# A four-layer transformer block on one core: fixed expert regions, placement in two halves, tiles found by a table

## The chip, the cores and the metric

The kernel runs on one core of a Trainium2 chip. Its time is the device time of one execution in microseconds (us); the figure compared is the median over the runs of a kernel. The engines are PE (TensorE), ACT (ScalarE), DVE (VectorE), POOL (GpSimd) and SP (SyncE, which issues nearly all plain DMAs); each runs its own instruction stream in order, and they meet through semaphores.

## The reference, cut to what matters

Four layers, each `x = x + attention(norm(x)) + ffn(norm(x))`, on 8 sequences of 256 tokens (2048 tokens) of width 128, float32. The reference numbers the layers 0 to 3; the text below calls them layers one to four. The change touches the routed experts of layers three and four:

```python
# layer three (L2_ffn): one expert of 8 for each token
indices_s = jnp.argmax(gates, axis=1); scores = jnp.max(gates, axis=1)
for e in range(8):
    mask = (indices_s == e)[:, None]
    out = out + mask * (gelu(x @ w1[e] + b1[e]) @ w2[e] + b2[e])
out = out * scores[:, None]
# layer four (L3_ffn): two experts of 8 for each token
top_logits, sel = jax.lax.top_k(xt @ w_gate, 2); probs = softmax(top_logits)
y = einsum(silu(xt @ w1[e]) * (xt @ w3[e]), w2[e])      # for each e
out = sum_k probs[:, k] * y[sel[:, k]]
```

## The kernel before, in words

Activations lie feature-major in SBUF (`x`, `xn`: 128 x 2048). In the layers with experts each token is turned token-major, and its row is written ("scattered") by indirect DMAs on POOL into a DRAM table `xg`, sorted by expert, 128 tokens a DMA. The rows then come back in tiles of 128, go through the expert's matrices and are scattered to `yg`. Layer three always runs 24 tiles and layer four 39, whatever the draw: each expert's rows begin at a multiple of 128 in a compact table of 27 or 42 tiles, so the start of an expert depends on how many tokens all experts before it hold. The tables are cleared once, at the start of the program.

The routing of layers 0, 2 and 3 (in code numbers) is `r_pe_tokens`, `r_act` and `r_dve`: PE makes the token rows and the 8 logits of three token tiles at a time (`t0` to `t5`), DVE copies the logits (L619), ACT the rows (L551). DVE then works on all 2048 tokens at once, in tensors of 128 x 128 (16 token tiles by 8 experts) or 128 x 16: the best expert (L626 to L630, twice in layer four), the bf16 choices `selb` (L634, L640), then it waits for PE's counting matmuls (L529, L530), and makes the running counts (L646 to L649), the expert starts (L675 to L682), the slots (L686 to L689), in layer four the two weights (L692 to L696), and last the experts' table `etab` (L699 to L710), from which loops read the expert of each tile. `scatter` (L731) waits for these: 16 indirect DMAs in layer three, 32 in layer four and 32 in layer one.

The order of work is written out by hand, engine by engine.

- Start: SP loads inputs and weights, clears `xg` of layer one, loads `w0` and `w1`, then issues 23 clears of the other two tables (`clear`, L2705). Then it waits for layer one's scatter, loads its rows (L946), and stores expert outputs `yg0` in five pieces as they are made (L949); POOL gathers them (L742) when all five are in.
- Layer three: `r_dve(2)`, then `p2_dve` (the projections' bf16 parts; L2163 is its last line), then the loop. SP stores parts (L2197), and loads packed parts of one sequence with six DMAs (`pack`, L2204) and three tiles a sequence (`load`, L2208). In the stream of turn `b` SP issues load 3b+3, then `pack(b+1)` once the last scores of sequence b-1 (`S{b-1}_7`) are done, then loads 3b+4 and 3b+5. The first three tiles are loaded by POOL (L2271) after the scatter. PE turns a tile (L2293), runs the first and second expert matmuls (L2301, L2310) between the attention's scores (L2324) and values (L2343); DVE `fetch`es weights and rows (L2468 to L2474).
- Layer four: `r_dve(3)`, projections (L2577, L2574), attention, and, while POOL still scatters, nothing more to do. Then `x3_sync` loads tiles (L1193, four buffers), PE turns three tiles (L1210) before it starts the first expert matmuls (L1216), DVE fetches (L1258 to L1262), POOL scatters the results (L1201).

The expert number of a tile comes into an engine's registers by `experts_of` (L1180): a register load and register arithmetic.

## Time and profile before

| | us |
|---|---|
| median of 3 runs | 839.84 |
| lowest, highest | 834.29, 840.74 |
| the profiled execution | 838.6 |
| its span, first to last instruction | 836.8 |

Busy shares of the span: PE 87%, PE weight loads 54%, DVE 51%, ACT 38%, POOL 25%. Mean granted TensorE clock 0.948 of full speed. HBM read 52.89 MB, written 26.12 MB.

Shares are averages over stages with different limits, so the trace is read stage by stage. Layer one runs to about 200 us, layer two to 498, layer three to 676, layer four to the end. In a row, the number in brackets is the idle time of that engine just before, and what ended it; "issue" means nothing that the profile shows. SPq, DVEq and PEldq are sequencer or queue work, not counted as busy.

### The profile page before, as it was taken

How to read it: one execution, taken by the hardware profiler on the slowest of the kernel's cores; microseconds unless marked ns; L12 is line 12 of the kernel's file. 1: busy time of each engine (PE TensorE's matmuls, PEld its weight loads, DVE VectorE, ACT ScalarE, POOL GpSimd, SP SyncE). 2: the span in 40 equal slices, each digit the busy share in tenths (PEclk: the TensorE clock that was granted, in tenths of full speed). 3: DMA queues.
4: the chain of work that ended last, by engine and by line, in shares of the span. 5: the costliest groups of instructions: out<-in, count | busy, mean ns of one | idle time of the engine just before them, and what ended most of it. 6: DMA issues, size and time to landing. Idle time of an engine off the chain costs nothing.

```text
span 836.8 us, 12583 instructions
## 1 busy us (share of the span) xinstructions
PE 732.0 (87%) x4447; PEld 448.3 (54%) x4447; DVE 430.6 (51%) x1095; ACT 322.0 (38%) x659; POOL 211.1 (25%) x249
## 2 busy tenths in 40 slices
PE   5999899897899999999999988969999968609993
PEld 2443676343344444554677645747777636509992
DVE  3777453345421211443688623826766666607883
ACT  5342334434532333313566655432323564402220
POOL 0275000774200000001000001632232202754552
PEclk9999999998999999999999987979999999859996
DMA  9997001152035220003363017685667000112224
GB/s 348 424 214 157 7 26 38 45 47 10 22 74 106 51 57 13 25 15 70 63 112 61 4 51 327 173 191 101 129 119 125 27 26 6 56 54 59 79 72 156
DMA packets 83725, 78.26 MB, mean 94 GB/s; under 512 B 8482, under 2 KB 78011, under 8 KB 82769
## 3 DMA queue, kind: packets, MB, share of 16 engines
q1 hardware_dynamic: 77968, 67.51, 32.7%
q0 software_dynamic: 5696, 9.96, 5.5%
q8 instruction: 36, 0.59, 0.3%
q14 instruction: 25, 0.20, 0.1%
HBM read 52.89 MB, written 26.12 MB: 94 GB/s over the span
## 4 chain that ended last, share of the span: by engine, by line
PE 66%; DMA 8%; ACT 6%; DVE 6%; issue 5%; POOL 4%; SPq 4%; DVEq 1%; POOLq 0%; ACTq 0%
PE ps L1574 13%; DMA work<-xg 6%; SPq L2204 4%; PE ps L1216 3%; PE ps L869 3%; POOL xg L731 3%; PE ps L884 3%; PE ps L885 3%; PE ps L1683 2%; PE ps L995 2%; PE ps L981 2%; PE ps L983 2%; PE ps L539 2%; PE ps L1610 2%; PE ps L1658 2%
## 5 line engine op out<-in xcount | busy, mean ns | idle before, releaser
L1574 PE MATMUL ps<-work,wb 128*128 128x512 f32 x256 | 112.3, 593 | 0.0
L731 POOL DMA_INDIRECT xg<-work,slots x80 | 82.8, 1035 | 79.3 <-DVE work L655 32.2
L1574 PEld LDWEIGHTS ps<-work,wb 128*128 128x128 f32 x256 | 47.7, 190 | 55.9 <-issue 55.8
L1799 ACT ACTIVATE work<-ps,cols 128x512 f32<-128x512 f32 x32 | 22.0, 687 | 94.3 <-PE ps L1574 94.3
L2417 ACT ACTIVATE work<-ps,work 128x128 f32<-128x128 f32 x96 | 27.4, 369 | 77.2 <-PE ps L2301 77.2
L742 POOL DMA_INDIRECT work<-yg,slots x32 | 32.3, 1010 | 79.6 <-DMA yg<-work 70.1
L2492 DVE TENSOR_TENSOR work<-ps,wb 128x512 f32<-128x512 f32 x64 | 42.0, 683 | 11.5 <-PE ps L2324 11.3
L1216 PE MATMUL ps<-work 128*128 128x128 f32 x312 | 45.5, 292 | 2.0 <-DVE work L1262 1.5
L1201 POOL DMA_INDIRECT yg<-work x39 | 38.0, 973 | 36.1 <-DVE work L1278 20.3
L1834 ACT ACTIVATE work<-ps 128x1024 f32<-128x1024 f32 x32 | 32.8, 1023 | 34.5 <-PE ps L1658 34.3
L2765 POOL MEMSET work<- 11x4096 bf16 x1 | 3.5, 3504 | 161.4 <-ACT work L1363 161.4
L2276 POOL DMA_INDIRECT yg<-work,wb x24 | 23.7, 986 | 80.7 <-DVE work L2483 80.7
L1216 PEld LDWEIGHTS ps<-work 128*128 128x128 f32 x312 | 39.7, 200 | 6.3 <-DVE work L1262 5.2
L1249 ACT ACTIVATE work<-ps 128x256 f32<-128x256 f32 x39 | 15.0, 384 | 72.1 <-PE ps L1216 72.1
L1862 DVE SCALAR_TENSOR_TENSOR work<-ps,cols,work 128x512 f32<-128x512 f32 x16 | 11.7, 749 | 60.2 <-ACT work L1788 46.3
L1888 DVE TENSOR_REDUCE work<-ps 128x2 f32<-128x512 f32 x64 | 41.0, 683 | 0.0
L1883 DVE TENSOR_REDUCE work<-ps 128x4 f32<-128x512 f32 x32 | 22.2, 693 | 32.3 <-PE ps L1631 32.2
L898 ACT ACTIVATE work<-ps 128x512 f32<-128x512 f32 x32 | 19.0, 596 | 45.8 <-PE ps L884 45.8
L884 PE MATMUL ps<-xn,wa 128*128 128x512 f32 x64 | 33.5, 605 | 1.9 <-DVE work L907 1.4
L885 PE MATMUL ps<-xn,wa 128*128 128x512 f32 x64 | 33.6, 607 | 0.0
L1258 DVE COPY work<-wa 128x512 f32 x39 | 17.6, 451 | 28.0 <-PE ps L1210 25.4
L1210 PE MATMUL ps<-tabs,work 128*128 128x128 f32 x39 | 11.3, 291 | 23.4 <-DMA work<-xg 23.4
(339 smaller groups left out, 1629.2 us busy)
## 6 DMA issues: line engine op xcount, KB each, us to landing
wa<-in_w SPq DMA_DIRECT2D x1, 7680.0 KB, 22.0
wa<-in_w SPq DMA_DIRECT2D x1, 6144.0 KB, 19.1
work<-parts_k SPq DMA_DIRECT2D x30, 192.0 KB
work<-parts_r SPq DMA_DIRECT2D x24, 192.0 KB
wa<-parts_q SPq DMA_DIRECT2D x18, 192.0 KB
wa<-parts_k SPq DMA_DIRECT2D x18, 192.0 KB
parts_k<-work SPq DMA_DIRECT2D x24, 128.0 KB, 2.4
wb<-in_w SPq DMA_DIRECT2D x1, 2816.0 KB, 26.4
```

The lines of the kernel that those rows point to most:

```text
L731: eng.indirect_dma_start(xg[L], bass.IndirectOffsetOnAxis(ap=slots[:, k, t:t + 1], axis=0), rows, None, bounds_check=SLOTS[L] - 1, oob_is_ ...
L742: eng.indirect_dma_start(GOT[0][:, k * N + t * P:k * N + (t + 1) * P], None, yg[0], bass.IndirectOffsetOnAxis(ap=slots[:, k, t:t + 1], axi ...
L884: eng.matmul(bank(n % 2), sf_w[SF_COL[n]][0], tile(xn, i), start=True, stop=True).then_inc(st.sem, 1)
L885: eng.matmul(bank(2 + n % 2), sf_w[SF_COL[n]][1], tile(xn, i), start=True, stop=True).then_inc(st.sem, 1)
L1201: eng.indirect_dma_start(yg[3], bass.IndirectOffsetOnAxis(ap=x_to[3][k], axis=0), x_out[3][k], None, bounds_check=2 * N - 1, oob_is_err=Fa ...
L1216: mm = eng.matmul(ps[:, G3_BANK[m % 3], n * P:(n + 1) * P], x_w[3][m % 3][:, n * P:(n + 1) * P], x_T[3][m % 3], start=True, stop=True)
L1574: mm = eng.matmul(bank(H_BANK[o]), tern[nm][:, k * 512 + o * P:k * 512 + (o + 1) * P], src[k], start=(k == 0), stop=(k == 3))
L1834: eng.activation(pt0[u % 2].rearrange("p (j c q) -> p c j q", j=4, c=2), ps[:, 3:5, :].rearrange("p c (j q) -> p c j q", j=4), ACT.Exp)\
L1888: eng.tensor_reduce(nmx[b % 2][:, at:at + 5:4], ps[:, n, :].rearrange("p (h k) -> p h k", h=2), AX_X, ALU.max, negate=True).then_inc(st.se ...
L2204: eng.dma_start(pk2[b % 2][rows, m], src[:, :, :, b * SEQ:(b + 1) * SEQ] .rearrange("j d h t -> (j d) h t")).then_inc(packed2[b % 2], 16)
L2417: a = eng.activation(x_h[2][m % 3][:, n * P:(n + 1) * P], ps[:, F2_BANK[m % 2], n * P:(n + 1) * P], ACT.Gelu, bias=x_b1[m % 3][:, n:n + 1])
L2492: eng.tensor_tensor(aT[g % 3], bank(S2_BANK[g % 2]), decay[:, n % 4 * T:(n % 4 + 1) * T], ALU.mult)\
```

## The change

- Each expert has a region of 2048 rows in `xg2` and `xg3`, which grow from 27 and 42 tiles to 129 tiles of 128 rows each (`ROW_TILES`; the last one stays zero). A token's slot needs only its expert's region and the count so far, not the totals of all experts.
- So tokens are placed in two halves of 8 token tiles: `r_half(L, eng, h)` with 64-wide tensors; half 1 adds half 0's totals ("base"). `scatter` starts half 0 before half 1 is placed. The groups of PE's token tiles become 3, 3, 2, 3, 3, 2, and the sixth group goes to PSUM bank 0 instead of 5, the counts having bank 5 for themselves.
- `r_tiles` makes a table `rtab` (the row of each tile) beside `etab`. It runs after `p2_dve` in layer three and after the attention in layer four.
- Every load of a tile now reads its row from `rtab` into a register (`tile_rows`).
- The clears become four DMAs a table with rows of 3 x 129 or 3 x 130 floats from one zero row, and move on SP from before the wait for layer one's scatter to behind the loads of its rows (`ef0_sync`).

```diff
-        SLOTS = {0: E * CAP, 2: (NTILES[2] + 3) * P, 3: (NTILES[3] + 3) * P}
+        SLOTS = {0: E * CAP, 2: ROW_TILES * P, 3: ROW_TILES * P}
...
+        CLEAR = [(0, 11), (11, 22), (22, 33), (33, 43)]
...
+        TOKEN_BANK = {0: [0, 1, 2, 3, 4, 5], 2: [0, 1, 2, 3, 4, 0], 3: [0, 1, 2, 3, 4, 0]}
...
+        def r_pe_half(L, eng, h):
+            st, dv = s[f"r{L}_pe"], s[f"r{L}_dve"]
+            n, half = P // 2, selb[:, h * (P // 2):(h + 1) * (P // 2)]
+            eng.wait_ge(dv.sem, dv.at(f"sel_{h}"))
+            eng.matmul(ps[:, COUNT_BANK, 2 * h * n:(2 * h + 1) * n], upto, half, start=True, stop=True)
+            eng.matmul(ps[:, COUNT_BANK, (2 * h + 1) * n:(2 * h + 2) * n], onesb, half, start=True, stop=True)\
+               .then_inc(st.sem, 1)
...
+            first = tab("first_row")
+            if h:
+                first = ex[:, 3, :]
+                did(eng.tensor_tensor(first, tab("first_row"), total(0), ALU.add), "base")
+            place(1)
...
+        def r_tiles(L, eng):
...
+            did(eng.tensor_tensor(ctmp, of_tile(end[0:1, :]), tab("tiles", 1).rearrange("p (t o) -> p t o", o=1)
+                                  .broadcast_to([1, MAX_TILES, E]), ALU.is_le), "cmp")
+            did(eng.tensor_reduce(exps, ctmp, AX_X, ALU.add), "cnt")
+            did(eng.tensor_tensor(ctmp, ctmp, of_tile(room[0:1, :]), ALU.mult), "rm")
+            did(eng.tensor_reduce(row, ctmp, AX_X, ALU.add), "rs")
...
+            did(eng.tensor_copy(rtab[:, :], row), "rtab")
...
+        def tile_rows(L, eng, m):
+
+            row = eng.value_load(rtab[0:1, m:m + 1], min_val=0, max_val=ROW_TILES - 1)
+            return xg[L][bass.ds(row * P, P), :]
...
         def scatter(L, eng):
...
+            for h in range(2):
+                eng.wait_ge(ac.sem, ac.at(f"c{3 * h + 2}"))
+                for k in range(CH[L]):
+                    eng.wait_ge(dv.sem, dv.at(f"g{k + 1}_{h}"))
+                    if L == 3:
+                        eng.wait_ge(dv.sem, dv.at(f"w{k + 1}t_{h}"))
+                    for t in range(h * HALF, (h + 1) * HALF):
...
@@ ef0_sync
                 eng.dma_start(chunk0_sb(xin0, c), chunk0(xg[0], c)).then_inc(xg0_loaded, 16)
+            clear(2, eng)
+            clear(3, eng)
             for c in range(NCH0):
                 eng.wait_ge(ac.sem, ac.at(f"out{c}"))
@@ x3_sync
+            eng.wait_ge(s["r3_dve"].sem, s["r3_dve"].at("rtab"))
             eng.wait_ge(scattered[3], 16 * NTOK * CH[3])
             for m in range(M3):
+                rows = tile_rows(3, eng, m)
                 if m >= 4:
                     eng.wait_ge(rd.sem, rd.at(f"r{m - 4}"))
-                eng.dma_start(x_in[3][m % 4], xg[3][m * P:(m + 1) * P, :]).then_inc(x3_loaded[m % 4], 16)
+                eng.dma_start(x_in[3][m % 4], rows).then_inc(x3_loaded[m % 4], 16)
@@ l2_pool
             values(0)
+            eng.wait_ge(s["r2_dve"].sem, s["r2_dve"].at("rtab"))
+            rows = [tile_rows(2, eng, k) for k in range(3)]
             eng.wait_ge(scattered[2], 16 * NTOK)
@@ l2_dve
-            r_dve(2, eng)
+            r_half(2, eng, 0)
+            r_half(2, eng, 1)
             p2_dve(eng)
+            r_tiles(2, eng)
@@ l3_pe
             for n, nm in enumerate(U3):
-                if n == 8:
-                    r_pe_counts(3, eng, COUNT_BANK)
+                if n == 3:
+                    r_pe_half(3, eng, 0)
                 p3_pe(eng, nm)
+            r_pe_half(3, eng, 1)
```

The instruction order of POOL in layer three, from the scatter to the first tiles, before (tabs<-work are the values' copies, work<-xg the three tiles):

```order
L731 DMA xg<-work,slots 3456x129 [waits zeroed2,r2_dve,r2_act,c2_pool0]
L731 DMA xg<-work,slots 3456x129 x15
L2264 COPY tabs<-work 128x16x8 [waits p2_act]
L2264 COPY tabs<-work 128x16x8
L2271 DMA work<-xg 128x129 [waits scattered2]
L2271 DMA work<-xg 128x129 x2
```

and of the change:

```order
L867 DMA xg<-work,slots 16512x129 [waits r2_act,r2_dve,zeroed2,c2_pool0]
L867 DMA xg<-work,slots 16512x129 x7
L867 DMA xg<-work,slots 16512x129 [waits r2_dve,r2_act]
L867 DMA xg<-work,slots 16512x129 x7
L2406 COPY tabs<-work 128x16x8 [waits p2_act]
L2406 COPY tabs<-work 128x16x8
L837 TENSOR_LOAD rtab [waits r2_dve]
L837 ISA x2
L837 TENSOR_LOAD rtab
L837 ISA x2
```

The scatter is cut in two, and three register reads, behind a wait for DVE's table, stand ahead of the first tile's load.

DVE in layer three, end of `p2_dve` to the loop's first register load, before:

```order
L2157 TENSOR_TENSOR wb<-ps,wb 128x512 [waits p2_pe] x2
L2163 SCALAR_TENSOR_TENSOR mats<-ps,tabs 128x512 [waits p2_pe]
L2163 SCALAR_TENSOR_TENSOR tabs<-ps,tabs 128x512 [waits p2_pe]
L1180 TENSOR_LOAD etab [waits parts2_out3,parts2_out2,ld_w23,parts2_out1,parts2_out0]
L1180 ISA x2
```

and of the change, up to the table `rtab`:

```order
L2305 SCALAR_TENSOR_TENSOR tabs<-ps,tabs 128x512 [waits p2_pe]
L811 TENSOR_TENSOR ex<-work 128x8
L812 TENSOR_TENSOR work<-tabs,ex 128x128 [waits r2_dve]
L815 TENSOR_REDUCE ex<-work 128x8 [waits r2_dve]
L816 SCALAR_TENSOR_TENSOR ex<-one,ex 128x8 [waits r2_dve]
L817 TENSOR_SCALAR ex<-ex 128x8 [waits r2_dve]
L818 TENSOR_TENSOR tile_ex<-ex,tabs 1x336 [waits r2_dve]
L820 TENSOR_REDUCE tile_ex<-tile_ex 1x42 [waits r2_dve]
L821 TENSOR_TENSOR tile_ex<-tile_ex,ex 1x336 [waits r2_dve]
L822 TENSOR_REDUCE tile_ex<-tile_ex 1x42 [waits r2_dve]
L824 TENSOR_SCALAR tile_ex<-tile_ex 1x42 [waits r2_dve]
L825 CAST rtab<-tile_ex 1x42 [waits r2_dve]
```

Twelve instructions (one of them, L823, not shown) now stand between the last projection work and the table for which POOL waits; four more make `etab`.

SP in layer four, from the copies of layer three's results to the first tiles, before:

```order
L2242 DMA wa<-yg 128x512 x4
L1193 DMA work<-xg 128x130 [waits scattered3]
```

and of the change:

```order
L2384 DMA wa<-yg 128x512 x3
L837 TENSOR_LOAD rtab [waits scattered3,r3_dve]
L837 ISA x2
L1333 ISA
L1333 DMA work<-xg 128x130
L837 TENSOR_LOAD rtab
L837 ISA x2
```

Each of the 39 loads gets a register load and three register instructions ahead of it, the first of them behind the scatter.

## Rows read from the trace of the kernel before

**Rows 1.** Timeline of SP in layer one: start us, us, queue, line, operation, count.
```profile
20.74 46.34 SPq L2705 DMA_DIRECT2D xg<-work  x23
78.22 2.56 SPq L946 DMA_DIRECT2D work<-xg  x5
```
**Rows 2.** Timeline of POOL (scatter, gather) and PE in layer one.
```profile
33.75 1.12 POOL L731 DMA_INDIRECT xg<-work,slots  x1 [32.23 <-DVE work L655]
...
76.11 0.97 POOL L731 DMA_INDIRECT xg<-work,slots  x1 [0.31 <-issue]
147.22 1.04 POOL L742 DMA_INDIRECT work<-yg,slots  x1 [70.14 <-DMA yg<-work]
...
85.34 1.07 PE L958 MATMUL ps<-tabs,work 128*128 128x128 f32 x8 [2.55 <-issue]
```
**Rows 3.** Windows, layer one: busy times, then granted clock, DMA share, GB/s.
```profile
30.00:34.00 4.00, 3.89 (x10) 1.50 (x9) 3.69 (x14) 0.84 (x2) 0.25 (x1) 1.00 0.94 406
...
54.00:58.00 4.00, 4.00 (x11) 1.76 (x10) 3.96 (x8) 2.35 (x10) 3.09 (x4) 1.00 1.28 165
```
**Rows 4.** Timeline of layer three before its loop: DVE, POOL, PE.
```profile
526.35 0.17 DVE L689 CAST slots<-rk 128x16 uint32<-128x16 f32 x1
526.56 0.50 DVE L699 TENSOR_TENSOR tile_ex<-ex,tabs 1x336 f32<-1x336 f32 x1
...
552.23 0.69 DVE L2163 SCALAR_TENSOR_TENSOR tabs<-ps,tabs 128x512 f32<-128x512 f32 x1 [0.20 <-PE ps L2090]
...
527.42 1.06 POOL L731 DMA_INDIRECT xg<-work,slots  x1 [12.34 <-DVE tile_ex L699]
...
555.80 1.68 POOL L2271 DMA_DIRECT2D work<-xg  x3 [5.51 <-DMA xg<-work,slots]
...
558.05 0.48 PE L2293 MATMUL ps<-tabs,work 128*128 128x128 f32 x1 [4.36 <-DMA work<-xg]
```
**Rows 5.** Line L1180, register loads on PE's sequencer: ns min/median/max, first and last start.
```profile
L1180 PEldq TENSOR_LOAD <-etab x21: 297/302/495, 559.7 to 814.3; - x21
...
L1180 PEldq SEQ_ASSERT  x21: 24/24/24, 560.5 to 814.9; - x21
```
**Rows 6.** Timeline of layer three's loop, PE and SP, and a window of it.
```profile
568.45 0.33 PE L2293 MATMUL ps<-tabs,work 128*128 128x128 f32 x1 [0.94 <-DMA work<-xg]
...
562.28 8.06 SPq L2208 DMA_DIRECT2D work<-xg  x4
...
591.26 3.56 SPq L2208 DMA_DIRECT2D work<-xg  x3
...
592.00:596.00 4.00, 4.00 (x54) 3.21 (x55) 3.09 (x10) 1.39 (x6) 1.42 (x3) 1.00 0.94 160
```
**Rows 7.** Timeline of layer four up to the scatter: DVE and PE.
```profile
693.04 0.18 DVE L619 COPY work<-ps 128x24 f32<-128x24 f32 x1 [0.59 <-PE ps L539]
...
705.14 0.29 DVE L688 TENSOR_REDUCE rk<-work 128x16 f32<-128x128 f32 x1
...
706.37 0.40 DVE L696 COPY work<-rk 128x16 f32<-128x16 f32 x2
...
694.46 7.03 PE L2577 MATMUL ps<-xn,mats 128*128 128x512 f32 x16
```
**Rows 8.** Timeline of layer four: POOL's first scatter, SP's first loads, PE.
```profile
707.43 0.98 POOL L731 DMA_INDIRECT xg<-work,slots  x1 [11.30 <-DVE work L687]
...
749.49 15.27 SPq L1193 DMA_DIRECT2D work<-xg  x12
...
752.89 2.08 PE L1216 MATMUL ps<-work 128*128 128x128 f32 x8
```
**Rows 9.** Tiles `yg` and `xg`: ns min/median/max of one, first and last start.
```profile
L1201 POOL DMA_INDIRECT yg<-work x39: 969/970/1079, 759.9 to 821.1; - x39
...
L1193 SPq DMA_DIRECT2D work<-xg x39: 319/320/433, 749.5 to 808.9; - x39
...
DMA to landing us min/median/max: 1.8/6.5/28.4
```

More of the change, by code:

```diff
@@ L520, in build, with group @@
         wc = cols[:, COL_AT["gate2"][0]:COL_AT["gate2"][0] + E]
-        def group(g):
-            return range(3 * g, min(3 * g + 3, NTOK))
+        def group(L, g):
+            if L == 0:
+                return range(3 * g, min(3 * g + 3, NTOK))
+            a = HALF * (g // 3) + 3 * (g % 3)
+            return range(a, min(a + 3, HALF * (g // 3 + 1)))
+        TOKEN_BANK = {0: [0, 1, 2, 3, 4, 5], 2: [0, 1, 2, 3, 4, 0], 3: [0, 1, 2, 3, 4, 0]}
+        assert all(group(L, g)[-1] // 3 == g for L in (0,) for g in range(6))
         def r_pe_counts(L, eng, k):
```

327 lines of the change are left out of this document (203 added, 124 removed).

## The prediction

> **What bounds the kernel now.** PE is busy 87% of the span, but the change touches the stretches where PE is not the bound, so I read the waits for those stretches: the timeline of SP and POOL for layer one, of DVE, POOL and PE around layer three's scatter, the loop's windows with their DMA share, then the same for layer four.
>
> In layer one the reader sees POOL scatter from 33.75 to 77 us, SP load the rows at 78.22, and PE stand still for 2.55 us until 85.34 with those rows missing [rows 1, 2]. Before that the DMA engines are full with the 23 clears: share 1.28, 165 GB/s [rows 3].
>
> In layer three the first slots are ready at 526.52 and POOL starts 0.9 us later; its three tiles are loaded at 555.80, when the scatter has landed, and PE turns the first at 558.05, having idled 4.36 us [rows 4]. From there it is soon SP's loads that bound PE: the turn at 568.45 waited 0.94 us for a load issued at 562.28 behind a pack, and in the loop's pack phase the DMA engines are 0.94 busy [rows 6].
>
> In layer four POOL's scatter sets the end of the stage: it starts at 707.43, takes 32 steps of 0.98 plus 0.30 us, SP loads at 749.49, PE's expert matmuls start at 752.89 [rows 8]. The loop then runs at (821.1 - 759.9) / 38 = 1.61 us a tile [rows 9].
>
> **Layer one: the clears move.** With all steps at 1.277 us (0.97 and 0.31) POOL's last scatter would start at 33.75 + 31 x 1.277 = 73.3 instead of 76.11 [rows 2]. I put the extra 2.8 us down to the clears that filled the DMA engines, and they go. The loads start 2.8 us earlier; PE waited only 2.55 us, being busy until 82.79 (85.34 - 2.55), so the gain is 2.5 us. Bounds: 0 (the slow steps have another reason) and 2.55.
>
> What the move adds: two tables of 129 x 128 rows, 8.52 + 8.59 = 17.1 MB, in eight DMAs of about 1,400 pieces of 1,548 or 1,560 bytes, behind the loads, from about 78 us. Next on the same queue are the five `yg0` stores; POOL's gather waits for the last and starts at 147.22 [rows 2]. So the clears cost nothing if they drain by about 142 us on the new clock. At the 406 GB/s of the weight loads they take 42 us, at the 165 GB/s of the old clears (rows of 516 or 520 bytes, beside the scatter) 104 us [rows 3]. The new pieces are three times as long and nothing else moves then, so I take 50 us: drained near 128, cost 0. The other end is +40 us.
>
> **Layer three: scatter earlier, tiles later.** DVE's 128 x 128 operations take 0.29 us and 128 x 16 ones 0.17 [rows 4, 7], with some 0.035 between; I estimate 0.22 + 0.035 for 64 wide. Half 0's slots then come about 3.5 us earlier and POOL starts near 523.9. That alone could bring `L2271` forward by as much. But POOL now waits for `rtab` first. DVE's projection work ends at 552.92 [rows 4], bound by PE, and 0.5 us later in the change, since PE must wait for half 1's `selb` ahead of its fourth projection unit. Then twelve operations: four of 336 elements at 0.53 (L699: 0.50), two of 128 x 128 at 0.32, six small at 0.21: 4.0 us. `rtab` is ready at 557.4. Then three register reads on POOL. On PE's sequencer one runs from 559.7 to 560.52, 0.82 us, of which the load itself is 0.30 [rows 5]. On POOL none is shown: bounds 0.3 (the three overlap) and 1.2 (the longest load, 0.495, with as long a gap), I take 0.82, 2.5 us for three. Load issue at 559.9, plus the 2.25 us that stand between 555.80 and 558.05: PE turns the first tile at 562.2, 4.1 us late. Until 568.45 PE had 0.94 us of slack [rows 6], so 3.2 us go onto the path. Bounds +1.1 and +4.3.
>
> Each of the 21 later loads on SP gets such a read too. In the loop a load stands behind its pack: issued at 591.26, with DMA still 0.94 busy in 592 to 596 [rows 6]. An issue 0.8 us later still finds its turn in the queue, so I cost it at nothing. Without that cover it is 7 turns x 0.82 = 5.7 us. Half 0's and half 1's 31 operations of 64 replace 28 mostly 128 wide; DVE reaches `p2_dve` about 1.8 us earlier, which PE's unbroken stream there hides.
>
> The Trainium skill (DMA: Bandwidth & Descriptors, Queues, rings and completion order) says that on each DMA engine the descriptors of a ring are consumed in ring order. By that rule the cover holds, and 0.8 us of later issue costs nothing; if loads could pass a pack's data the 5.7 us would count. The row's 0.94 is what the sum goes by.
>
> **Layer four: the scatter.** Third logits copied at 693.2 [rows 7], 0.2 earlier with a group of two. Thirteen operations of half 0: 12 x 0.26 + 0.2 = 3.3, to 696.3. Three more logit copies, to 696.9; ACT's three row copies end about 1 us later. PE's third projection unit, in bank 0, now waits for them (PE had started at 694.46 and does one in 7.03/16 x 2 = 0.88), so the counts come near 699.1. Eight operations 2.1, five small ones (weights) 0.9: 702.1. The old chain ended at 706.57 (first half of the L696 row) and POOL started 0.86 later [rows 7, 8]; so now 703.0, a gain of 4.4. Half 1's choices take 3.4 us more, its counts wait for PE's last projection, near 707.5, and fifteen operations follow: 711.5. POOL has half 0's sixteen steps until 723.4: no gap. Attention is late by some 2 us and `r_tiles` adds 5, to about 736, while the scatter lands near 745: hidden. If that cover were gone, the loads would wait for `rtab`.
>
> After the scatter SP does read, issue, read, issue. PE turns three tiles before its first expert matmul, so three reads (2.5 us), two issues (0.8), a landing (1.8 at least, [rows 9]) and the turn (0.3) stand there: 5.4 us, against 752.89 - 749.49 = 3.4 before. Net -4.4 + 2.0 = -2.4. With a read at 0.3: -3.9. At 1.2: -1.3. In the loop a load costs SP 0.82 + 0.32 and some 0.2 of address work, 1.35 of 1.61 us, with four buffers behind it: nothing.
>
> The Trainium skill (Runtime: NRT & Kernel Launch, The ~15µs preamble/postamble breakdown) gives a register load as about 1.3 us, from HBM. The trace's reads, 0.30 for the load, disagree. By 1.3 us the whole read would be some 1.8 us, a tile of layer four's loop 2.3, and the time near 870: the second rival at its worst.
>
> **Sum.** -2.5 + 3.2 - 2.4 = -1.7 us. The profiled execution took 838.6, so 836.9; it stood 1.2 below the median of the three runs, 839.84, and the median should be 838.1. A measurement of this kernel can tell 1%, 8.4 us, from no change.
>
> **The rivals.**
>
> 1. *Reads overlap.* They cost 0.3 each: layer three +1.6, layer four -3.9, with layer one -2.5: -4.8, 835.0. For it: the load itself takes 0.30 [rows 5]. Against it: 0.82 from its start to the end of the check behind it, and arithmetic needs the loaded value. With the scatter's steps also a little faster it may pass 8.4 us.
>
> 2. *SP's reads pace layer four's loop* (slower). The point is where a read costs SP more than 1.61 - 0.32 - 0.2 = 1.09 us; then SP bounds the 39 tiles. At 1.4 us a tile takes 1.92: (1.92 - 1.61) x 39 = 12, less the 3 us that four buffers absorb, and the six reads ahead of the two loops cost 6 x 0.58 = 3.5 more: +12.5, 850.6. For it: no read on SP is in the trace, and one elsewhere took 0.495. Against it: the 21 of PE have a median of 0.302 and end after 0.82.
>
> 3. *The clears drain late* (slower). `yg0` stores stand behind 17.1 MB. The point is 142 us, 64 us after their start, 267 GB/s. At 200 GB/s they drain at 164: +22 us, 860. For it: 165 GB/s in the only window of clears. Against it: that window had short pieces and the scatter; the trace has 406 GB/s with long ones. The same section of the Trainium skill, ring order, is what makes these stores wait; if stores could pass the clears this rival would be void.
>
> 4. *The change doesn't do what it says*: half 1 late, the scatter broken in two. Half 1 has over 11 us to spare. The order shows the two halves; I give it nothing.
>
> **How the numbers follow.** Forecast 838.1: 0.60. Overlapping reads, 835: 0.17, of it 0.08 beyond 1% faster. SP pacing: 0.11, of it 0.08 beyond 1% slower. Late clears: 0.12, of it 0.10. So faster 0.08, within 1% 0.74, slower 0.18. The likeliest case has its own range of 833 to 844. The range asked for takes in the cheap reads with half a per cent for the runs' own spread (834 to 841) and SP pacing at 1.4 us: 831 to 852.
>
> **What would show it.** Right: PE's L958 counterpart starts near 82.9, first `yg` gather near 144.7; POOL's first scatter of layer three near 524 but PE's first turn near 562 less the 2.5 of layer one (559.7); in layer four scatter start 4.4 us earlier relative to the layer's start, and 5.4 us from the first tile read to the first expert matmul. Wrong: `TENSOR_LOAD <-rtab` groups on SP whose steps exceed 1.1 us, SP's loads back to back with PE waiting for `work<-xg` throughout layer four's loop; POOL's gather starting well after 147; PE waiting longer than before for each turned tile of layer three's loop.

## The result, and the profile after

The changed kernel is slower: 847.33 us (median of 17 runs) against 840.82 (17 runs of the kernel before beside them), ratio 1.009 with a 95% interval of 1.0065 to 1.0116. Forecast were 838.1. The profiled execution took 851.08 us, its span is 849.4 (before 836.8).

A second measurement of the same kernel, later, gave 1.0119 (1.0089 to 1.0148) and a profile of span 843.3: single executions of one kernel lie several us apart, so the table below uses many profiles.

The page of the changed kernel, its clock and DMA slices (40 slices of 21 us):

```profile
PEclk9999999997899999999999998978999999868996
DMA  9911999525027131003354017683666110112224
GB/s 343 422 70 58 259 260 265 134 49 29 1 57 129 29 73 29 19 20 69 59 97 77 4 47 338 182 174 66 119 128 112 33 50 6 51 51 64 75 75 155
```

The DMA engines are now nearly idle in slices 3 and 4 (42 to 85 us, 0.1 busy) and full in slices 5 to 7, where the new clears run at 259 to 265 GB/s. They come exactly ahead of the stores of layer one. Timeline of SP there (start us, us, queue, line, operation, count), and under it the landing of the five stores, issue to landing in us, min/median/max; then the same stores in the kernel before:

```profile
81.11 2.58 SPq L1082 DMA_DIRECT2D work<-xg  x5
83.73 52.44 SPq L2866 DMA_DIRECT2D xg<-work  x8
136.22 18.70 SPq L1087 DMA_DIRECT2D yg<-work  x5
...
DMA to landing us min/median/max: 6.5/8.4/18.7
```

```profile
106.57 37.91 SPq L949 DMA_DIRECT2D yg<-work  x5
...
DMA to landing us min/median/max: 2.3/2.3/2.5
```

SP cannot even issue the first store before 136.22, where the kernel before issued it at 106.57: issuing the eight clears holds SP 52 us (5 loads of 256 KB took it 2.6). It looks as if one goes out only as those before it drain: an issue takes 7.1 us in the median, and 2.13 MB at 262 GB/s take 8.1 (an estimate; no run separates the two). The window in which the stores are waited for still shows the clears (busy times, then granted clock, DMA share, GB/s):

```profile
130.00:145.00 15.00, 15.00 (x60) 10.68 (x59) 6.41 (x16) 5.07 (x12) 0.00 (x0) 1.00 1.08 268
```

Timeline of POOL, PE and ACT in layer one:

```profile
36.63 1.12 POOL L852 DMA_INDIRECT xg<-work,slots  x1 [34.97 <-DVE work L686]
...
79.00 0.97 POOL L852 DMA_INDIRECT xg<-work,slots  x1 [0.30 <-issue]
...
88.66 1.07 PE L1096 MATMUL ps<-tabs,work 128*128 128x128 f32 x8 [2.98 <-issue]
...
159.53 1.04 POOL L878 DMA_INDIRECT work<-yg,slots  x1 [79.55 <-DMA yg<-work]
...
207.50 1.28 ACT L895 ACTIVATE work<-work,rk 128x128 f32<-128x128 f32 x4 [8.12 <-DMA work<-yg,slots]
```

Against [rows 2]: from the first to the last scatter 42.37 us, before 42.36, so no step got faster. From SP's loads of the rows to the first gather 159.53 - 81.11 = 78.4 us, before 147.22 - 78.22 = 69.0. The last rows of the gather are then missing at the end of the layer, which ACT waits 8.12 us for; in the kernel before it does not wait there.

Layer three before its loop (POOL's scatter, DVE's table, SP's pack, POOL's loads and their landing, PE):

```profile
530.57 1.06 POOL L867 DMA_INDIRECT xg<-work,slots  x1 [7.38 <-DVE work L738]
...
563.90 0.17 DVE L825 CAST rtab<-tile_ex 1x42 int32<-1x42 f32 x1
...
562.35 0.80 SPq L2346 DMA_DIRECT2D work<-parts_r  x1
...
566.77 1.74 POOL L2415 DMA_DIRECT2D work<-xg  x3 [13.05 <-issue]
...
DMA to landing us min/median/max: 5.8/6.2/6.4
...
564.98 1.04 PE L2470 MATMUL ps<-work 72*128 72x128 bf16 x8 [5.52 <-DVE etab L829]
573.21 0.47 PE L2439 MATMUL ps<-tabs,work 128*128 128x128 f32 x1 [7.20 <-DMA work<-xg]
```

The layer's first copy on POOL stands at 520.12 here and at 512.02 before. Counted from it, the scatter starts 10.45 us in (before 15.40, [rows 4]), but the loads are issued 46.65 in (before 43.78) and PE's first turn is 53.09 in (before 46.03). The table is written at 564.07. The scatter's last step began at 552.22; in e2 below the loads go out 7.2 us after that step, so here the scatter had landed near 559.4 and the table came 4.7 us after it. By then SP is issuing the second pack, and the loads take 6.2 us to land. PE itself waits for the late tables too: 5.52 us for `etab`, which `r_tiles` writes after `rtab`, before its first scores, and then 7.20 us for the rows, the wait that ends last. With PE standing for most of 559 to 573, its clock is mostly at the lower of its two levels (1.2 GHz) in 568 to 580: granted 0.54, where the kernel before has 0.75 at the same distance from the layer's start.

```profile
568.00:580.00 12.00, 5.21 (x33) 3.82 (x34) 3.99 (x15) 1.14 (x4) 1.03 (x3) 0.54 0.42 73
```

Layer four: scatter, first load, first turn, first expert matmul, and the register reads (ns min/median/max, first and last start):

```profile
718.88 0.98 POOL L867 DMA_INDIRECT xg<-work,slots  x1 [4.42 <-DVE work L745]
...
761.80 60.31 SPq L1333 DMA_DIRECT2D work<-xg  x39
...
763.76 0.45 PE L1350 MATMUL ps<-tabs,work 128*128 128x128 f32 x1 [17.40 <-DMA work<-xg]
764.78 0.48 PE L1350 MATMUL ps<-tabs,work 128*128 128x128 f32 x1 [0.57 <-DMA work<-xg]
...
766.12 1.92 PE L1356 MATMUL ps<-work 128*128 128x128 f32 x8
...
L837 SPq TENSOR_LOAD <-rtab x60: 263/270/832, 574.7 to 820.7; - x60
...
L837 POOLq TENSOR_LOAD <-rtab x3: 285/290/504, 564.1 to 565.5; - x3
```

The layer's first matmul on PE is at 693.54, before at 677.74, so the scatter starts 25.34 us in instead of 29.69: 4.35 earlier. The loop's 39 loads take 60.3 us, before 59.7.

All profiles of this study side by side, in us. Layer one is counted from its first scatter to POOL's first memset of layer two (201.25 before), layer two from there to POOL's first copy of layer three, layer three to PE's first matmul of layer four, the last column to the span's end. The edits are named in the next section.

```
                        first    layer   layer   layer   layer    ratio to before
                        scatter  one     two     three   four on  (95% interval)
before                  33.75    167.5   310.8   165.7   159.1
e6 before, clears moved 37.22    169.5   311.8   166.6   159.5    1.0027 (1.0004 to 1.0051)
after                   36.63    174.0   309.5   173.4   155.9    1.0090 (1.0065 to 1.0116)
r1 after, again         35.58    173.9   307.4   170.9   155.6    1.0119 (1.0089 to 1.0148)
e1 clears late          38.09    175.8   309.5   170.8   155.6    1.0145 (1.0100 to 1.0190)
e5 4 clears early       35.52    169.0   312.0   171.1   155.7    1.0083 (1.0053 to 1.0112)
r2 4 early, again       34.37    174.5   309.5   171.6   155.5    1.0097 (1.0068 to 1.0126)
s1 3 early              38.03    169.4   312.0   170.7   155.9    1.0043 (1.0019 to 1.0067)
e2 table early          35.49    173.9   307.3   166.5   156.8    1.0061 (1.0037 to 1.0086)
r3 table early, again   35.47    173.1   311.8   166.8   155.6    1.0089 (1.0056 to 1.0122)
e3 reads ahead          35.58    172.9   311.6   169.7   154.2    1.0094 (1.0062 to 1.0127)
e4 late, table, reads   37.76    176.5   311.7   166.8   155.5    1.0067 (1.0038 to 1.0097)
e7 4 early, table       34.31    171.1   309.5   164.0   155.5    0.9981 (0.9955 to 1.0007)
r4 the same, again      33.85    174.1   309.5   166.6   157.0    1.0020 (0.9992 to 1.0047)
e8 4 early, table,reads 37.66    169.1   311.5   162.5   153.6    0.9991 (0.9967 to 1.0016)
s2 3 early, table       37.97    169.2   311.5   161.0   156.5    0.9988 (0.9955 to 1.0022)
s3 3 early, table,reads 33.98    170.9   309.5   163.8   155.2    0.9966 (0.9938 to 0.9994)
s4 s2, reads twice      33.95    170.6   309.5   163.6   159.9    1.0016 (0.9985 to 1.0047)
```

Of the columns, layer four is the steadiest. Layer two moves by 4.7 us although nothing in it was edited, and it moves with PE's clock near its start. Granted in its first and second 10 us are 0.77 and 1.00 in r1 and e2 (307.4 and 307.3 us), 0.84 or 0.85 and 0.83 in the changed kernel and six others (309.5), and 0.70 and 0.66 in e5 and s1 (312.0), with r3, e3, e4 and e6 within 0.03 of those two (311.6 to 311.8). The second 10 us of r1, and of e5:

```profile
219.52:229.52 10.00, 7.65 (x19) 3.33 (x18) 3.66 (x6) 5.96 (x8) 3.43 (x9) 1.00 0.01 2
```

```profile
214.52:224.52 10.00, 7.63 (x10) 3.02 (x11) 2.30 (x4) 5.21 (x7) 3.44 (x9) 0.66 0.00 1
```

So the column of layer one by itself says too much of the edits there. From the first scatter to layer three it is 483.1 us on average in the five profiles with the changed kernel's layer one (changed kernel, r1, e2, r3, e3), 479.8 in the kernel before and e6, and 481.0, 484.0 and 481.4 in e5, r2 and s1: 3.3 us lost and 1.0 regained, where layer one alone says 5.1 and 2.6.

The first scatter moves by 4.3 us, with the clock: in the six profiles in which it comes by 34.4, PE's granted clock is 1.00 through 16 to 26 us; in the twelve in which it comes at 35.5 or later, the edited kernel before (e6) among them, it is at 0.5 for 2 to 6 us there. One kernel has it both ways (e5 and r2), so no edit makes it, and it is left out of every account below.

### The profile page after: what moved, and what is told of

It is laid out like the page before. It is cut to its first block, busy times and chain, and to the rows that moved or that the text cites. A ratio compares the mean times of both kernels' runs of the same rounds, so it can differ in the third digit from the quotient of the medians.

```text
span 849.4 us, 12963 instructions
## 1 busy us (share of the span) xinstructions
PE 734.5 (86%) x4451; PEld 449.7 (53%) x4451; DVE 441.5 (52%) x1152; ACT 321.9 (38%) x660; POOL 211.2 (25%) x249
## 4 chain that ended last, share of the span: by engine, by line
PE 59%; DMA 9%; DVE 7%; issue 7%; POOL 7%; ACT 5%; SPq 5%; DVEq 1%; POOLq 0%; ACTq 0%
PE ps L1714 13%; DMA work<-xg 5%; POOL work L878 3%; SPq L2346 3%; POOL xg L867 3%; PE ps L1356 2%; PE ps L1823 2%; PE ps L1133 2%; PE ps L1119 2%; PE ps L1121 2%; PE ps L1005 2%; PE ps L573 2%; PE ps L1750 2%; PE ps L1020 2%; PE ps L1798 2%
## 5 line engine op out<-in xcount | busy, mean ns | idle before, releaser
L2639 DVE TENSOR_TENSOR work<-ps,wb 128x512 f32<-128x512 f32 x64 | 42.0, 683 | 10.8 <-PE ps L2470 10.5
L1167 DVE TENSOR_TENSOR work<-work,ps 128x320 f32<-128x320 f32 x32 | 15.6, 487 | 30.9 <-PE ps L1121 29.0
```

The source lines that it names most:

```text
L2639: eng.tensor_tensor(aT[g % 3], bank(S2_BANK[g % 2]), decay[:, n % 4 * T:(n % 4 + 1) * T], ALU.mult)\
```

## The experiments

**e1, clears behind the stores.** The suspicion after the first reading: the clears hold the stores back.

```diff
-            clear(2, eng)
-            clear(3, eng)
             for c in range(NCH0):
                 eng.wait_ge(ac.sem, ac.at(f"out{c}"))
                 eng.dma_start(chunk0(yg[0], c), chunk0_sb(xin0, c)).then_inc(yg0_stored, 16)
+            clear(2, eng)
+            clear(3, eng)
```

> The changed kernel with one edit: the eight clears of layers three and four are issued behind the five stores of layer one's results, not ahead of them. Theory A (the clears hold the stores back: in the changed kernel the five stores landed 8.4 us after issue instead of 2.3, and the gather began 12.3 us later than before, 2.9 of which the program already had at its first scatter): the stores land in about 2.3 us, the gather begins 6 to 9 us earlier than in the changed kernel, and the kernel takes about 840.8 us (ratio to the kernel before 1.000, between 0.998 and 1.003). Rival B (the gather, now beside 17.1 MB of clears, becomes as slow as the stores were): the gather's 32 steps take over 40 us where they took 35, and the time stays near 847. Rival C (the late start is the start-up clock alone): no gain, 847. If the clears end after layer two's first maxima want them, a wait on them shows on VectorE and the time is above 847.

Measured 852.04 us, ratio 1.0145: slower still. The gather did start 8.2 us sooner after the loads (152.84 - 82.58 = 70.3 us). POOL issued its 32 steps as fast as ever, but the data came behind the clears: 10.3 us from issue to landing in the median, 2.7 in the changed kernel. At the end of the layer ACT waited 8.74 us for them. POOL's first gather with the landing of the 32, ACT's wait and a window of the gather:

```profile
152.84 1.04 POOL L878 DMA_INDIRECT work<-yg,slots  x1 [71.39 <-DMA yg<-work]
DMA to landing us min/median/max: 7.2/10.3/16.8
...
210.74 1.28 ACT L895 ACTIVATE work<-work,rk 128x128 f32<-128x128 f32 x4 [8.74 <-DMA work<-yg,slots]
...
180.00:190.00 10.00, 9.93 (x26) 4.36 (x25) 5.08 (x10) 2.93 (x7) 7.56 (x9) 1.00 1.08 172
```

So theory A was right about the stores and wrong about the layer, and rival B wrong about where it would show: from its first to its last step POOL took 41.0 us, as in both kernels (40.8; the 35 of the expectation was too low), and the landing behind them was late. The clears cost here as well, because something is still queued behind them.

**e2, the table in DVE's idle hole.** DVE finishes the projections' operations at 551.8 in the changed kernel and waits for PE until 558.6 before the last two (L2305). The edit calls `r_tiles(2, eng)` between them, and leaves the two operations of `den` and `w1` behind.

```diff
             same = tab("grp").rearrange(...)
+            r_tiles(2, eng)
             for n in range(2):
                 eng.wait_ge(pe.sem, pe.at(f"s{n}"))
...
             p2_dve(eng)
-            r_tiles(2, eng)
+            r2_den(eng)
```

> The changed kernel with one edit: the twelve operations that make layer three's table of rows, and the four after them, stand ahead of the last two products of the projections on VectorE, where the trace shows an idle hole of 6.8 us (551.8 to 558.6), not behind them. Theory A (the table is the last thing that the first three tile loads wait for, and being late they also queue behind the second pack, landing 6.2 us after issue instead of 2.1): the table stands near 555.5 instead of 564.1, the loads are issued when the scatter has landed, ahead of the pack, and land in about 2.1 us; the first turn of TensorE comes 7 to 10 us earlier than in the changed kernel, the kernel takes about 840 us (838 to 843; ratio 0.997 to 1.003). Rival B (only the table's own lateness counts, the pack delays TensorE as long in any case): a gain of 1 to 3 us, 845. Rival C (the scatter's last landing is the later one): gain under 2 us.

Measured 844.0, ratio 1.0061. Table, loads with their landing, first turn, and the window that answers to the one of 568 to 580 above (both 48 to 60 us into the layer):

```profile
552.47 0.17 DVE L825 CAST rtab<-tile_ex 1x42 int32<-1x42 f32 x1
...
555.96 1.74 POOL L2421 DMA_DIRECT2D work<-xg  x3 [5.39 <-DMA xg<-work,slots]
...
DMA to landing us min/median/max: 2.9/3.2/3.3
...
559.27 0.47 PE L2445 MATMUL ps<-tabs,work 128*128 128x128 f32 x1 [1.70 <-DMA work<-xg]
...
556.96 0.61 PE L2476 MATMUL ps<-work 72*128 72x128 bf16 x8 [0.94 <-DVE rk L835]
...
564.70:576.70 12.00, 10.52 (x110) 7.68 (x108) 6.46 (x19) 3.42 (x12) 1.03 (x1) 0.82 0.50 83
```

Now the scatter, not the table, releases the loads; they land in 3.2 us, PE waits 0.94 before its first scores instead of 5.52 and 1.70 for the rows instead of 7.20, and gets clock 0.82 instead of 0.54. The turn comes 42.6 us into the layer (53.1 with the late table, 46.0 before), 10.5 sooner; the layer is 6.9 us shorter, within 1 us of the kernel before, though the turn comes 3.4 earlier than there. Why it gains no more is not shown. By the medians it gains 3.3 us, where theory A had it at 840.

**e3, the reads ahead.** SP reads the three entries of a sequence before its waits and its pack, and layer four's first four before it waits for the scatter.

```diff
             for b in range(B):
+                if b + 1 < B:
+                    ahead = [tile_rows(2, eng, 3 * b + 3 + k) for k in range(3)]
...
+            ahead = [tile_rows(3, eng, m) for m in range(4)]
             eng.wait_ge(scattered[3], 16 * NTOK * CH[3])
             for m in range(M3):
-                rows = tile_rows(3, eng, m)
+                rows = ahead[m] if m < 4 else tile_rows(3, eng, m)
```

> The changed kernel with one edit: SyncE reads the table entries of a sequence's three tiles in one go at the head of the sequence, before the wait and the pack, and in layer four the first four entries before it waits for the scatter. Nothing else moves. Theory A (a register read between a pack and a load delays the load by 1.3 us, and the loop of layer three loses 1.6 us to it; in layer four the three reads before the first matmul cost 2.0 us): the loop's eight sequences take 1 to 2 us less, layer four's first turn comes 0.8 to 2.0 us sooner after the last scatter; the kernel takes 844 us (842.5 to 846; ratio 1.002 to 1.006). Rival B (the reads are hidden behind the transfers as I had put them): within 1 us of the changed kernel, 847, ratio 1.008 to 1.010.

Measured 847.1, ratio 1.0094: by itself no gain that its median shows, while the profile has layer four at 154.2 instead of 155.7. Inconclusive alone; s3 and s4 came back to it.

**e4, all three.**

> The three edits together: clears behind the stores, the table in the idle hole, the reads ahead. If the three costs stand in different stages and add up (about 6.5, 7 and 3 us), the kernel takes 831 us (828 to 835; ratio 0.985 to 0.993), faster than the kernel before by what layer four gains from its earlier scatter and layer three from its own. If they hide one another the sum is smaller: 836 or more.

Measured 846.73, ratio 1.0067. Layer three is mended (166.8), layer one is as bad as in e1 (176.5). The 831 expected from the sum fell short with e1's part.

**e5, layer three's clears early.** The changed kernel's DMA engines stand idle while POOL scatters. The edit moves `clear(2, eng)` ahead of `ef0_sync`, so that 8.5 MB are cleared there and 8.5 MB behind the loads.

```diff
-            clear(2, eng)
             clear(3, eng)
...
+            clear(2, eng)
             ef0_sync(eng)
```

> The changed kernel with one edit: layer three's four clears (8.5 MB) are issued ahead of layer one's tile loads, where the DMA engines of the changed kernel moved 53 GB/s or less from 48 to 76 us; layer four's four (8.5 MB) stay behind the loads. At the 246 to 285 GB/s that the clears ran at, each half takes 30 to 35 us, so both are done by 120, ahead of the first of the five stores. Theory A (a backlog of clears in front of the stores, which in the changed kernel reached to 157, costs layer one 6.5 us, and behind the stores it did the same to the gather): from the first scatter to the start of layer two 167.5 us as before (166.5 to 168.5), where the changed kernel took 174.0; the time is about 841.5 (839 to 844, ratio 1.000 to 1.005). Rival B (clears beside the scatter delay the scatter's landing or the tile loads by more than they save): the loads begin over 3 us later after the first scatter than the 44.5 us of the changed kernel, and the time stays at 845 or more.

Measured 846.62, ratio 1.0083, though its profile has layer one at 169.0: five us gained there, of which layer two, with its low clock at the start, takes 2.5 back (312.0 against 309.5). The median was expected near 841.5. The repetition (r2, below) shows a second way in which the edit can miss.

**e6, the kernel before with its clears moved** behind the tile loads, nothing else.

> The kernel before with one edit: its clears of layers three and four (9.4 MB) stand behind layer one's five tile loads, not ahead of them. My prediction blamed 2.5 us of slow scatter steps (1.3 to 1.9 us in place of 1.06) on those clears. Theory A (the slow steps belong to GpSimd's own course: the changed kernel shows them at the same places with the DMA engines nearly idle): the steps stay, from the first to the last scatter 42.4 us as before, and the time is 840.2 (ratio 0.998 to 1.002). Rival B (the clears do slow them): 39.9 us, and 837.7 (ratio 0.995 to 0.998). It also shows whether TensorE's granted clock falls to 0.50 at 20 to 24 us, as in all five profiles of the changed kernel and its variants (first scatter at 35.5 to 38.1 us), or stays at 1.00, as in the one of the kernel before (33.75): if it is chance it may fall here too; if the change brings it, not.

Measured 841.48, ratio 1.0027, a little above the 0.998 to 1.002 of theory A. From first to last scatter 79.58 - 37.22 = 42.36 us with nothing beside them. The steps of the kernel before (with clears), of the changed one and of this one, whose DMA engines move 4 GB/s in the window shown:

```profile
L731 POOL DMA_INDIRECT xg<-work,slots x32: 971/972/1898, 33.8 to 76.1; - x32
```

```profile
L852 POOL DMA_INDIRECT xg<-work,slots x32: 971/972/1897, 36.6 to 79.0; - x32
```

```profile
L731 POOL DMA_INDIRECT xg<-work,slots x32: 971/972/1892, 37.2 to 79.6; - x32
...
52.00:56.00 4.00, 4.00 (x10) 1.71 (x9) 3.50 (x5) 2.04 (x7) 3.08 (x4) 1.00 0.02 4
```

The slow steps (1.06 to 1.9 us in place of 0.97) are, besides the first (1.12), the same six of 32 in all of them. Theory A holds for the steps; the gain that I had forecast for layer one does not exist. Layer one is 2.0 us longer than in the profile of before, all of it between the loads and the gather. About 1 us of it comes at once: with clears right behind them the slowest of the five loads lands 6.0 us after its issue instead of 5.0, and PE's first turn is 8.2 us after the loads instead of 7.1. For the rest, PE's granted clock was 0.50 to 0.88 in 88 to 92 and 1.00 in the kernel before.

**e7 and e8, early clears with the table, and with the reads.**

> The changed kernel with two edits: layer three's clears ahead of layer one's loads, and layer three's table in VectorE's idle hole. If the two costs add (6.5 us in layer one; 6.9 us in layer three by the profile, 3.3 by the medians): 835 to 838 us, ratio 0.994 to 0.999, a little faster than the kernel before, by the 2.6 to 3.1 us that layer four gains from its scatter in halves. If something shared takes the gain (the gather of layer one or the scatter of layer three): 841 or more.

> The same with a third edit, SyncE's table reads ahead of its waits. By the profile of the run that had this edit alone, layer three was 3.7 us shorter and layer four 1 us, by its median nothing was gained. Theory A (the reads cost where they stand between a pack and a load): 1 to 4 us below the run without the third edit, 832 to 836. Rival B (hidden, the profile's difference was chance): within 1 us of it.

Measured 837.17 (0.9981) and 837.76 (0.9991). Either is 10 or 11 thousandths better than the changed kernel; the third edit is within the noise by the medians, 1.5 and 1.9 us by layers three and four of the profiles. The 1.5 is not a gain: in e8, as in s2, the scatter starts 8.78 us after POOL's first copy, in all others of the changed kernel's kind 10.45, so the count starts 1.7 us later there.

**r1 to r4, a second time, on one chip.** The edits had been timed on different chips, so the changed kernel, e5, e2 and e7 went side by side (5, 6, 7 and 12 runs).

> The changed kernel itself, once more, beside the next three on one chip. So far its edits were timed on different chips, and the single profile of the changed kernel (span 849.4) lay 3.9 us above the median of its runs. Theory A (layer one's stores wait for clears, layer three's loads for the table): ratio 1.009 again (1.007 to 1.011); in its profile layer one from first scatter to layer two's start takes 174 us (173 to 175), layer three 170.5 to 173.5 against 165.7 of the kernel before.

> The changed kernel with layer three's clears ahead of layer one's loads, repeated beside it. Its first median was only 0.7 us below the changed kernel's, while layer one in its profile was 5.0 us shorter. Theory A (a real gain of about 5 us): 3.5 to 6 us below the changed kernel of this call, ratio 1.002 to 1.005. Rival B (the profile was chance, or something later takes the gain): within 1.5 us of it.

> The changed kernel with layer three's table in VectorE's idle hole, repeated. Theory A: layer three 166.5 us in the profile (165.5 to 167.5), 4 to 7 us below the changed kernel of this call.

> Both edits, repeated: 836 to 839 us, ratio 0.996 to 1.000. If the two edits are independent, what this run gains over the changed kernel of this call is the sum of what the two before gain, within 2 us.

Measured 848.29, 847.08, 844.59 and 841.47 us; ratios 1.0119, 1.0097, 1.0089, 1.0020. Alone the edits gain 1.2 and 3.7 us on r1, less than expected, and together 6.8, which is the sum within the 2 us named. In r2 layer one was as long as without the edit. SP's loads, the window before them and the landing of the scatter's 32 DMAs, first r2:

```profile
82.47 2.56 SPq L1082 DMA_DIRECT2D work<-xg  x5
...
76.00:80.00 4.00, 3.83 (x10) 1.79 (x10) 3.95 (x7) 0.60 (x1) 1.41 (x2) 1.00 0.87 194
DMA to landing us min/median/max: 5.7/7.8/8.8
```

and e5:

```profile
80.01 2.57 SPq L1082 DMA_DIRECT2D work<-xg  x5
...
76.00:80.00 4.00, 3.83 (x9) 1.45 (x9) 3.97 (x7) 1.20 (x2) 2.56 (x2) 1.00 0.26 73
DMA to landing us min/median/max: 2.1/7.4/8.9
```

In r2 the loads begin 48.1 us after the first scatter, in e5 and in all others but r4 (47.5) 44.5. The early 8.5 MB are not done when the scatter's last steps are issued: the engines are still 0.87 busy in 76 to 80, and the scatter lands behind them, its fastest DMA after 5.7 us, where in e5 it took 2.1. SP itself was free from 62.6 on, so it is the scatter that it waited for. PE then stands 7.12 us for its first rows (3.16 in e5). The cost moved from one side of the loads to the other. It came on one chip (r2, r4) and not on another (e5, e7), whose engines moved the early clears faster.

**s1, s2, three of the eight early.** To take the backlog away from both sides, 6.4 MB go ahead of the loads and 10.7 behind.

```diff
+            clear(2, eng, slice(0, 3))
             ef0_sync(eng)
...
-            clear(2, eng)
+            clear(2, eng, slice(3, 4))
             clear(3, eng)
```

> The changed kernel with three of the eight clears ahead of layer one's loads (6.4 MB), five behind (10.7 MB). Theory A (a backlog on either side is what costs): the early ones end by 70, the late ones by 128, the loads begin 44.5 us after the first scatter, the gather 70.5 to 71.8 us after the loads (changed kernel 77 to 78.4), layer one takes 169 to 171 us (changed kernel 173 to 174), and the time is 3 to 5 us below the changed kernel: 843 to 845, ratio 1.004 to 1.007. Rival (clears cost layer one wherever they stand): 847, 1.009 or more.

> The same with layer three's table in VectorE's idle hole. By the stages of the profiles so far (layer three 171.6 us in six profiles with the late table, 166.2 in five with the early one): 5 us below the run without it, 838 to 840, ratio 0.997 to 1.001.

Measured 847.02 (ratio 1.0043; its median lies above the mean of its twelve runs, 846.0) and 839.69 (0.9988). In s1 the engines are idle in 76 to 80 and no longer full in 124 to 132:

```profile
76.00:80.00 4.00, 3.82 (x10) 1.38 (x8) 3.62 (x5) 1.20 (x2) 3.39 (x3) 1.00 0.02 0
...
124.00:132.00 8.00, 8.00 (x35) 5.71 (x34) 3.97 (x11) 2.71 (x6) 0.00 (x0) 1.00 0.77 188
```

The loads begin 44.5 us after the first scatter, the gather 70.9 us after them, and layer one takes 169.4 us, in s2 169.2. That is as long as in e6, the kernel before with its clears moved (169.5), 1.9 more than in the kernel before itself.

**s3, s4, the price of a read.** s3 is s2 with the reads ahead, s4 is s2 with each of SP's 60 reads made twice.

> The same with SyncE's reads ahead of its waits. Theory A (the reads cost a little): layer four 153.5 to 154.5 us instead of 155.6, layer three 1 to 2 us less, 2 to 4 us below the run without it: 835 to 837, ratio 0.994 to 0.998, the version that beats both kernels. Rival B: within 1 us of it.

> The second run of this call with each of SyncE's 60 reads made twice. One tile of layer four now takes TensorE about 1.57 us, and SyncE's read with its issue 1.0 to 1.2. Theory A (a read is about 0.7 to 0.85 us, and it is free only while SyncE stays below the pace of TensorE): SyncE then needs 1.8 to 2.0 us a tile, layer four's loop of 39 tiles is paced by it and grows by 9 to 16 us, layer three by 1 to 6 us; 848 to 860 us, ratio 1.01 to 1.024. Rival B (reads overlap or cost under 0.35 us): under 3 us more than the run without them.

Measured 837.42 (0.9966, 0.9938 to 0.9994) and 842.15 (1.0016). First turns of layer four: s2 with one read a load, then s4 with two and its group of reads:

```profile
750.03 0.45 PE L1355 MATMUL ps<-tabs,work 128*128 128x128 f32 x1 [17.59 <-DMA work<-xg]
750.99 0.48 PE L1355 MATMUL ps<-tabs,work 128*128 128x128 f32 x1 [0.51 <-DMA work<-xg]
```

```profile
748.47 0.45 PE L1356 MATMUL ps<-tabs,work 128*128 128x128 f32 x1 [18.08 <-DMA work<-xg]
749.97 0.48 PE L1356 MATMUL ps<-tabs,work 128*128 128x128 f32 x1 [1.04 <-DMA work<-xg]
...
L842 SPq TENSOR_LOAD <-rtab x120: 262/270/849, 561.7 to 810.0; - x120
```

PE's second turn, waiting for its load both times, comes 0.96 us after the first with one read and 1.50 with two, so a further read costs SP 0.54 us. Layer four grew by 3.4 us only (159.9 against 156.5), not by the 9 to 16 expected: the 39 loads are issued 1.60 us apart on average in s2 (748.0 to 808.7) and 1.69 in s4 (746.5 to 810.7), so at two reads SP stands just at PE's pace. Layer three did not grow at all (163.6 against 161.0 and, with the reads ahead, 163.8 is no difference that one profile shows). s3 is the version that beats both kernels, by 2.9 us against the one before (0.0034 x 840), with an interval that leaves out 1 narrowly. It is the best of many variants, measured once, and its 2.3 us over s2 lie within the noise, so that it is the best of them is not shown.

## Why the prediction was wrong, by its own steps

**Layer one, forecast -2.5, measured +5.1.** Five profiles with the clears where the change puts them have 173.6 us on average, the kernel before and e6 168.5. Two steps failed.

The first: "I put the extra 2.8 us down to the clears that filled the DMA engines". e6 shows the same slow steps with idle engines. The bound of 0 that the prediction named was the true value. The profile of before could not tell, but six slow steps among 25 ordinary ones were a weak sign of contention: the others took 0.97 us in the full windows too. What the clears slowed was the landing of the scatter's DMAs (7.9 us in the median before, 2.2 in the changed kernel), not their steps.

The second: "I take 50 us: drained near 128, cost 0". Clears and, behind them, stores kept the engines full from 83.7 to about 157, at 241 to 282 GB/s in windows of 5 us from 90 on. The 50 us stand for 342 GB/s, near the fast one of the two rates named, 406 and 165 [rows 3], while the break-even, 267 GB/s, lay near their middle, 286. And the 165 were put down to short pieces and the scatter together; e6, whose old clears of 516 and 520 bytes run after the scatter, has 175 to 197 GB/s in 92 to 108, so the scatter was the lesser part.

The third rival had mechanism, place and about the point right: at 262 GB/s in 84 to 145 us, just short of it, the stores land late and the gather starts 9.4 us later after the loads. By an estimate 4 to 5 of the 9.4 are the late clears, and 5 more the stores' own 1.3 MB at 262 GB/s, which the kernel before moved piece by piece as they were made and the rival's point of 142 us left out. About 3 us of the delay are covered (between POOL's last gather step and layer two stand 12.25 us before and 9.21 now), so it costs 6.5 in this profile.

e1 and r2 show the same backlog behind what is queued next there, gather or scatter, and e5 and s1 that layer one falls to 169 us where there is none. By the ring order that the prediction cites from the Trainium skill (DMA: Bandwidth & Descriptors, Queues, rings and completion order) stores wait for clears of their own queue, and the trace agrees (8.4 us to landing instead of 2.3). That scatter and gather, which POOL issues on another queue, waited as well is shown by r2 and e1.

**Layer three, forecast +3.2, measured +5.2.** Six profiles with the late table average 171.4 us, the kernel before and e6 166.2. The scatter came 4.95 us earlier where 3.5 was forecast, and the loads were issued 46.65 us into the layer, where the prediction's 559.9 is 47.9: those terms were a little pessimistic. What failed is "plus the 2.25 us that stand between 555.80 and 558.05". That landing belonged to loads ahead of the second pack; issued behind it they take 6.2 us where they took 2.1, and PE's first turn is 7.1 us late, not 4.1. The prediction asked what the loop's loads find in the queue and not what these three find. It also had only POOL wait for the tables, while PE waits for `etab` before its first scores; that wait ends first, so it does not set the turn. On top PE's clock fell (0.54 for 12 us; 0.82 in e2, 0.75 before). e2 mends it all at once: table earlier, landing 3.2, clock up, layer back at 166.5. How the 5.2 us divide between the later turn and the clock no run shows.

**Reads of a register, forecast 0.82 us each and free in the loops.** Right in kind. On SP the load is 0.27 us, and one more read costs 0.54, so the 0.82 was too much. From the landing of layer four's scatter to the first expert matmul the reads add 1.8 us: 766.12 - 761.80 = 4.32 where 752.89 - 749.49 = 3.40 stood, and SP's first load is 42.92 us after the first scatter instead of 42.06. Forecast were 2.0. The second rival, SP pacing layer four's loop, was given 0.11 and is void at one read; s4 shows its point at two. The first rival (overlap) did not come either: the reads of POOL step by 0.7 us.

**Layer four, forecast -2.4, measured -3.6** (155.7 in six profiles against 159.3). The scatter starts 4.35 us earlier, forecast 4.4; with the 1.8 of the reads that leaves 2.6, and one more us came in the rest of the layer, in no single place that I could name.

**The sum.** +5.1 + 5.2 - 3.6 = +6.7 us, against 0.0090 x 840.8 = 7.6 and 0.0119 x 840.1 = 10.0 measured. Forecast was -1.7, so 8.4 us were missed: 7.6 in layer one, 2.0 in layer three, 1.2 of the other sign in layer four. With layer two taken in, where the five profiles are 1.8 us shorter, the stages give +4.9, some 3 to 5 us less than the medians; two profiles on the side of before (the kernel itself and e6), 7.8 us apart in span, cannot close that. That 847.3 lies between 831 and 852 is luck of a wide range: the direction was wrong, and the likeliest case was put at 833 to 844.

**What stays open.** The two repairs together gain more than apart. Averaged over their measurements the ratio is 1.0105 with neither, 1.0074 with the clears mended (e5, r2, s1), 1.0075 with the table mended (e2, r3), and 0.9996 with both (e7, r4, s2): 3.1 and 3.0 thousandths apart, 10.9 together. In the profiles with both, layer three is mostly shorter too (161.0 to 166.6) than with the table alone (166.5 and 166.8), in two of them by 1.7 us only through where the count starts (e8, s2). Side by side on one chip, r2 to r4, the excess is 1.9 us. Intervals of 2.5 to 3 thousandths a side could hide most of that; no experiment separated it.

## What to carry to other kernels

A large transfer with nothing waiting for it is still not free: ask at what time it drains, by a rate measured with its own piece size, and what is queued behind it, on its own queue and on others. When a table of addresses joins a load's waits, compute it in an idle hole ahead of the last thing the load waits for anyway, and see which transfer would get in front if it comes late. Before a slow step is put down to traffic beside it, look for the same step in a stretch without traffic.

## What the runs showed of the hardware

The clears of 1,548 and 1,560 bytes a piece, from SBUF to HBM, ran at 241 to 282 GB/s in windows of 5 us in the changed kernel; ahead of the loads, with the scatter's rows counted in, at 240 (r4) to 313 (e8) in windows of 4 us. Old ones of 516 and 520 bytes ran at 165 [rows 3] to 219 beside the scatter and, in e6, at 175 to 197 without it; weights came in at 406. A backlog on SP's queue delayed what POOL's queue carried by 3.6 us (r2: loads 48.1 us after the first scatter, not 44.5) and by some 10 (e1: from the end of the last gather step to ACT's use 15.9 us, in the changed kernel 6.1), with POOL's own steps unchanged at 0.97 us for the scatter and 1.00 for the gather. A register read on SP costs 0.54 us of its time, of which the load is 0.27. Besides the first (1.12), six of 32 scatter steps on POOL take 1.06 to 1.9 us in place of 0.97 at the same positions in the kernel before, the changed one, e6 and r4, with the DMA engines full or nearly idle. A wait of PE for its first rows of layer one of 2.4 to 3.6 us was followed in some profiles by 2 to 6 us at about half clock (r1, e1, e5, e6, e7) and in others not (2.55 us before, 2.98 in the changed kernel). Near layer two's start a granted clock of 0.66 instead of 1.00 over 10 us goes with a layer longer by 4.6 us (e5 against r1).
